# Another step between a norm's statistics and its rows, and maxima taken between two residual steps

### What is the reference?

```python
x = x + _L0_xattn_ref(_layernorm(x), ctx_1024, ctx_1024, ...)   # 16 heads, position bias
x = x + _L0_ffn_ref(_layernorm(x), ...)                         # routed + shared experts
x = x + _L1_xattn_ref(_layernorm(x), ctx_1024, ctx_1024)        # 16 x 16 heads of one token
x = x + _L1_ffn_ref(_layernorm(x), ...)                         # 8 experts, top 2
x = x + _L2_xattn_ref(_layernorm(x), ctx_1024, mask, ...)
x = x + _L2_ffn_ref(_layernorm(x), ...)
x = x + _L3_xattn_ref(_layernorm(x), ctx_1024, ...)
x = x + _L3_ffn_ref(_layernorm(x), ...)                         # 8 experts, top 2
```

### Which lines change?

In the first phase the statistics of both norms (group g's, and those of the previous group's layer-1 query) are taken before either's rows are written; the query's norm gets its own buffers. At the end of the turn the four residual sums stand between statistics and rows of layer 1's output norm. In the third phase the maxima of stream 0's next scores stand between the two streams' residual steps.

```diff
             def phase1(plan, turn, g, prev, last_turn=False):
-                norm(lambda t: xg(g, t), lambda t: XN[:, t, :], 1e-5, 2 * g + 1, "normed")
-                left = Pieces([] if prev is None else layer1_pieces(prev, 2 * prev + 1, prev + 1) + layer1_rows_out(prev, 2 * prev + 2))
+                norm_stats(lambda t: xg(g, t), 1e-5)
+                if prev is not None:
+                    layer1_query_stats(prev)
+                norm_apply(lambda t: xg(g, t), lambda t: XN[:, t, :], 2 * g + 1, "normed")
+                left = Pieces([] if prev is None else layer1_pieces(prev, 2 * prev + 1, prev + 1, ahead=True) + layer1_rows_out(prev, 2 * prev + 2))
...
-                some(L1_FRONT)
+                some(L1_FRONT - 1)
...
-                until("end")
+                until("out_stats")
                 dve.wait_ge(sem("x_biased"), g + 1)
                 for t in range(T):
                     ps, b = full(plan, turn, ("xo", t))
                     tt(xg(g, t), xg(g, t), ps[:, 0:D], ALU.add).then_inc(bank_empty[b], 1)
+                until("end")
...
+            def layer1_query_stats(g):
+                norm_stats(lambda t: xg(g, t), 1e-5, range(T), "_l1", STQ, MVQ, VEQ, times=float(HD))
...
-                pieces += [query_stats, query]
+                pieces += [query] if ahead else [query_stats, query]
...
-                return [out_stats, out_rows, "end"]
+                return [out_stats, "out_stats", out_rows, "end"]
...
                 add_out(0)
+                if following is not None:
+                    maxima(0, "s2", 0)
                 add_out(1)
                 dve.sem_inc(sem("x_done"), 1)
                 if following is not None:
-                    for u in streams:
-                        maxima(0, "s2", u)
+                    maxima(0, "s2", 1)
...
+            def layer1_query_power(g):
+
+                pool.wait_ge(sem("variance_l1"), 2 * g + 1)
+                pool.tensor_tensor(RSQ[:, :], VEQ[:, :], neg_half[:, :], ALU.pow).then_inc(sem("rstd_l1"), 1)
+
             def phase1(plan, turn, g, prev, sent=None):
                 power(2 * g + 1)
                 if prev is not None:
-                    power(2 * prev + 1, "_l1")
+                    layer1_query_power(prev)
```

More of the change, by code:

```diff
@@ L1831, in norm_stats, with norm_apply @@
                     dve.tensor_scalar(VE[:, lo:hi], MV[:, lo:hi, 1], eps, times, ALU.add, ALU.mult).then_inc(sem("variance" + stream), 1)
-            def norm_apply(src, dst, count, last=None, which=range(T), stream=""):
+            def norm_apply(src, dst, count, last=None, which=range(T), stream="", MV=MV, RS=RS):
                 dve.wait_ge(sem("rstd" + stream), count)
@@ L2071, in value_sum, with layer1_pieces @@
                 return dve.tensor_reduce(to, products.rearrange("p (t d h k) -> p t d h k", d=HD, h=4, k=nk).rearrange("p t d h k -> p (t d h) k"), AX, ALU.add)
-            def layer1_pieces(g, powers, shifts, part=range(T)):
+            def layer1_query_stats(g):
+                norm_stats(lambda t: xg(g, t), 1e-5, range(T), "_l1", STQ, MVQ, VEQ, times=float(HD))
+            def layer1_pieces(g, powers, shifts, part=range(T), ahead=False):
                 rows_t = lambda t: xg(g, t)
@@ L2104, in query @@
                 def query():
-                    norm_apply(lambda t: xg(g, t).rearrange("p (b m) -> p b m", b=4), lambda t: rows16(part)[:, :, t - lo, :], powers, None, part, "_l1")
+                    norm_apply(lambda t: xg(g, t).rearrange("p (b m) -> p b m", b=4), lambda t: rows16(part)[:, :, t - lo, :], powers, None, part, "_l1",
+                               *((MVQ, RSQ) if ahead else (MV, RS)))
                     dve.wait_ge(sem("ctx2_loaded"), 32 * (g + 1))
```

### What does the profiler show before the change?

One profiled execution on the slowest core, in us unless ns is written; L12 is line 12 of the kernel. 1 busy time (PEld: TensorE's weight loads), 2 busy tenths in 40 slices (PEclk: granted clock), 3 DMA queues, 4 the chain that ended last, 5 costly groups with the idle time before them and its releaser, 6 DMA issues.

```text
span 1553.8 us, 25598 instructions
## 1 busy us (share of the span) xinstructions
PE 1300.8 (84%) x8174; PEld 1068.0 (69%) x8186; DVE 816.9 (53%) x2266; ACT 447.3 (29%) x1130; POOL 289.3 (19%) x307
## 2 busy tenths in 40 slices
PE   5777597587678988999887777787889999999996
PEld 3554354445466677888766556565789999999996
DVE  2348868879777673222337676576642232232221
ACT  2735237146113241111322332323311111111111
POOL 2010020030110020000333453532331111111111
PEclk9987788688789998999888988888799999999999
DMA  9998050060562586898200110100768888888884
GB/s 337 355 265 190 0 189 24 0 213 0 184 233 99 187 322 233 297 306 298 68 27 14 32 38 27 38 31 3 281 254 291 317 306 326 308 322 312 310 325 141
DMA packets 116318, 291.52 MB, mean 188 GB/s; under 512 B 8192, under 2 KB 90528, under 8 KB 101024
## 3 DMA queue, kind: packets, MB, share of 16 engines
q1 hardware_dynamic: 106032, 273.00, 50.7%
q0 software_dynamic: 10224, 17.77, 4.5%
HBM read 218.84 MB, written 71.90 MB: 187 GB/s over the span
## 4 chain that ended last, share of the span: by engine, by line
PE 52%; issue 18%; DVE 14%; DMA 5%; POOL 5%; ACT 3%; SPq 1%; DVEq 0%; POOLq 0%; ACTq 0%
PE bank L867 48%; DMA work<-in_moe 3%; DVE work L2576 2%; POOL expert_rows_in L2960 2%; DVE stats L1822 2%; DVE extra L2071 1%; ACT work L1501 1%; PE bank L1214 1%; PE bank L966 1%; ACT norm_cols L1641 1%; DVE x_stream L2576 1%; DVE extra L2065 1%; PE bank L1173 1%; POOL rstd L2925 1%; DVE work L1816 1%
## 5 line engine op out<-in xcount | busy, mean ns | idle before, releaser
L867 PE MATMUL bank<-norm_cols,work 128*128 128x128 f32 x3424 | 421.6, 277 | 17.9 <-DMA work<-in_moe 11.1
L867 PEld LDWEIGHTS bank<-norm_cols,work 128*128 128x128 f32 x3424 | 411.1, 193 | 33.3 <-issue 22.1
L1816 DVE TENSOR_TENSOR extra<-bank,span 128x256 f32<-128x256 f32 x202 | 85.2, 424 | 375.6 <-ACT span L1600 375.6
L867 PE MATMUL bank<-work,extra 128*128 128x256 f32 x808 | 208.1, 381 | 0.0
L1600 ACT ACTIVATE span<-bank 128x256 f32<-128x256 f32 x202 | 77.6, 384 | 432.6 <-PE bank L867 432.6
L867 PEld LDWEIGHTS bank<-work,extra 128*128 128x128 f32 x808 | 139.1, 192 | 11.0 <-issue 0.2
L3115 POOL DMA_INDIRECT out_x<-att_rows,slot_token x39 | 60.7, 1557 | 341.6 <-ACT att_rows L1610 296.2
L867 PE MATMUL bank<-norm_cols,weights 128*128 128x128 f32 (+2 forms) x480 | 107.4, 387 | 18.5 <-ACT norm_cols L1641 11.3
L867 PEld LDWEIGHTS bank<-norm_cols,weights 128*128 128x128 f32 x480 | 82.2, 232 | 37.6 <-ACT norm_cols L1641 16.6
L2925 POOL TENSOR_TENSOR rstd<-var_eps,neg_half 128x4 f32<-128x4 f32 x18 | 18.4, 1019 | 467.4 <-DVE var_eps L1829 431.8
L867 PE MATMUL bank<-weights,norm_cols 128*128 128x512 f32 (+1 forms) x192 | 84.4, 586 | 8.3 <-ACT norm_cols L1641 5.5
(11 more groups left out here) (364 smaller groups left out, 1952.3 us busy)
## 6 DMA issues: line engine op xcount, KB each, us to landing
work<-in_moe SPq DMA_DIRECT2D x38, 2048.0 KB, 8.0
work<-in_moe SPq DMA_DIRECT2D x70, 1024.0 KB, 9.3
expert_rows_in<-zero SPq DMA_DIRECT2D x3, 5590.0 KB, 51.8
expert_rows_in<-zero SPq DMA_DIRECT2D x3, 5504.0 KB, 35.9
expert_rows_out<-zero SPq DMA_DIRECT2D x3, 5504.0 KB, 22.5
work<-in_moe SPq DMA_DIRECT2D x31, 512.0 KB, 5.7
weights<-in_moe SPq DMA_DIRECT2D x8, 1024.0 KB, 5.9
att_cols<-expert_rows_in SPq DMA_DIRECT2D x39, 130.0 KB
```

Of the source, the lines that this page charges most:

```text
L867: return pe.matmul(o, l, r, start=a, stop=z)
L1816: return dve.tensor_tensor(o, a, b, op)
```

### What were the times without the change?

| | before |
|---|---|
| median of three runs | 1555.16 us (1553.97 to 1561.32) |
| the profiled execution, its own time | 1555.54 us |
| its span | 1553.8 us |
| TensorE busy | 1300.8 us (84%) |
| VectorE busy | 816.9 us (53%) |
| ScalarE busy | 447.3 us (29%) |
| GpSimd busy | 289.3 us (19%) |
| mean granted clock of TensorE | 0.901 |

### Did it help?

Faster: a run takes 0.55% less time than it did.

| | before | after |
|---|---|---|
| median, 20 runs each | 1556.6 us (1551.88 to 1564.04) | 1551.34 us (1536.54 to 1558.81) |
| the profiled execution, its own time | 1555.54 us | 1548.26 us |
| its span | 1553.8 us | 1546.5 us |
| VectorE busy | 816.9 us | 814.2 us |
| mean granted clock of TensorE | 0.901 | 0.912 |

The ratio of the times over all runs is 0.9945, with a 95% interval from 0.9924 to 0.9966: 8.6 us off (1556.6 x 0.0055), between 5.3 and 11.8. The two medians of the table lie 5.3 us apart, the two means 8.4 us. The runs of one kernel differ by more than that, 12 us before and 22 us after, so differences of a few us are read from the traces, stretch by stretch.

The account below looks back on a forecast made before the run. VectorE was taken to pace the first phase, and stream 0's maxima behind stream 1's residual step to hold the group changes. 1555.2 - 11.5 - 1.4 gave about 1542 us, range 1534 to 1550.

Parts of the forecast that it names:

- 11.5 from the third phase: Three group changes: stream 0's maxima moved earlier bring the first division forward 4.5 us once, about 3.5 at the other two.
- 1.4 from the first: First phase: 2.3 us saved at the head of the second turn, less 0.3 us lost at each of three tails.
- the overlap of stream 0's work with stream 1's residual step: Group changes: ScalarE and TensorE do stream 0 under stream 1's residual step, as half the maxima move 3.9 us earlier.
- its way to a slower end: Third phase: TensorE stays at half clock through both streams, stream 1 ends no earlier, extra costs: 1559 us, chance 0.04.
- The step that failed: Group changes: the first division is held only by stream 1's sums and output rows, gaining 4.5 us once, about 3.5 twice.
- The head of the first phase: Start of a turn: statistics first hide VectorE's two waits of about 1.15 us; 2.3 us, counting in the second turn only.
- The tail: End of a first-phase turn: sums fill 1.13 us, but router's rows come about 0.3 us later, and TensorE passes that on.

### Why was the prediction right in its direction, and where it was not?

The forecast was 1542 us, 13 us off 1555.2: 11.5 from the third phase, 1.4 from the first. The kernel gained 8.6 us (ratio 0.9945, 0.9924 to 0.9966); on the forecast's base of 1555.2 us that ratio is 1546.6 us.

**The main cause.** The gain comes from the third phase, at the three changes of groups. With stream 0's maxima between the two residual steps and nothing else changed, the kernel had a ratio of 0.9939 (0.9915 to 0.9964), 9.5 us off; the first-phase parts alone gave 1.0002 (0.9978 to 1.0027). At a change of groups VectorE ends stream 0's residual step with a variance, and the next group's attention reaches it again when it divides stream 0's weighted values by their sums (the first division). The time from that variance to the first division was 10.2 to 11.4 us in all nine changes seen in three kernels without the early maxima (the kernel before, the one with the first-phase parts alone, the one with only the residual sums moved), 10.86 us in the mean, and 7.3 to 7.6 us, mean 7.37, in the six of the two kernels that take them early and otherwise keep ScalarE's order: 3.5 us at each change.

**What the 3.5 us are made of, and what of it is open.** The prediction counted the overlap of stream 0's work with stream 1's residual step. A second thing plays in, TensorE's clock. Before, TensorE stood 3.2 to 4.4 us for the late maxima and ran at 1.2 GHz for a while behind them: at the second change the product with ctx_cols took 3.62 us, and 1.89 us at 2.4 GHz. A kernel that left the maxima where they were and only gave TensorE the same product once more inside that pause kept full clock at all three changes, needed 8.56 us in the mean, and was 7.2 us faster than the kernel before (ratio 0.9954, 0.9929 to 0.9979). So in the kernel before the clock alone is worth 2.3 of the 3.5 us (10.86 to 8.56), and the overlap adds 1.2 us to that (8.56 to 7.37). From the variance to the same division of stream 1 the mean granted clock was 0.76 to 0.87 in the kernel before, and 1.00 once the pause held work. The Trainium skill, on the page "TensorE: Matmul & The Clock Gate" (section "What's actually happening"), says that "the default state is throttled, and activity releases the throttle"; the traces agree.

These shares depend on which is counted first, as clock and overlap shorten the same wait. In the changed kernel TensorE stands 2.40 us at the second change between the product with ctx_cols and the weighted values. That is more than the 2.0 us that the product and the turning ahead of it took longer at half clock (3.62 against 1.89 us, 0.66 against 0.41 us), so they would not have held the weighted values. At half clock only the weighted values themselves would have been later, by the 0.8 us between their 1.88 us before and 1.10 us after. By this estimate, which lets the half clock last as long as before, the overlap, counted first, has at least 2.7 of the 3.5 us, and the clock at most 0.8. No run had the early maxima at half clock, so the split of the gain stays open. The prediction used the half clock only as its way to a slower end; it was the state before, and the change removed it.

**The step that failed.** The prediction said that ScalarE and TensorE would do all of stream 0 under stream 1's residual step, so that the first division would wait only for stream 1's sums and VectorE's output rows: 3.5, 4.5 and 3.5 us. In the trace it gained 2.6, 4.1 and 2.9. TensorE got as far as the turned probabilities and the next product, and then stood 2.3 to 2.5 us, because ScalarE's program has stream 1's exponentials ahead of the copy of stream 0's probabilities. So stream 0's weighted values still waited for stream 1's maxima. With the copy moved ahead the first division came 1.0, 0.2 and 1.0 us sooner, 6.60, 7.03 and 6.26 us after the variance, where the forecast amounts to 6.7, 6.8 and 6.7; that run's ratio to the kernel before, 0.9944 (0.9918 to 0.9970), cannot resolve so little. At the second change the wait stayed, and the kernel's text offers a second reason for it there, not tried in a run: the weighted values are given the PSUM bank that stream 1's scores still hold. In the changed kernel ScalarE made the copy at 950.44 us at the second change, behind exponentials that had waited 3.50 us for the maxima at 949.28. The Trainium skill, page "PSUM — Partial Sum Buffer" (section "Engine vs sequencer instructions"), has ScalarE's queue as strict first in, first out; the trace agrees.

**The head of the first phase.** Forecast: 2.3 us, in the second turn only. In the trace the way from the turn's first statistics to the first maxima fell from 22.88 to 20.66 us there, as forecast, and in the other turns VectorE waits for TensorE's scores instead: 1.16 us in the third turn. Those turns came at 19.8 and 20.5 us, against 21.0 and 21.4; but with the first-phase parts alone at 21.0 and 21.6, so this is not shown to be the change's. In the whole kernel's time the 2.2 us are not seen. The trace after shows one way in which they shrink: TensorE, at half clock behind its wait at the tail, got its full clock back at 202.3 us, against 202.1 us in the kernel before, and of 2.0 us that the turn was ahead at the tail 0.9 were left a little later. That the same happens in most executions was not shown.

**The tail.** Forecast: 0.3 us lost in each turn, 0.9 in three, as the residual sums delay the router's rows. These rows did end 0.2 us later after the tail's first statistics (4.87 us against 4.65 in the second turn). But TensorE's transposition of the second norm's rows hardly moved: its first weight load came 0.05 to 0.26 us sooner, its first product 0.16 and 0.14 us later in two turns and 0.06 us sooner in the last. Before, that transposition followed the rows, now the router's product, and the two ends lie almost together. With only the residual sums moved the ratio was 0.9991 (0.9967 to 1.0016), which excludes neither a loss of 0.9 us nor none. By the trace the term is about 0.2 us in three turns, not 0.9.

**The size.** The sum was 13 us and 8.6 were measured (5.3 to 11.8). Of the difference, the third phase's first divisions explain 1.9 us (11.5 forecast, 9.6 in the trace), and the first phase's 1.4 us are not seen. The rest, about 1 us, lies within the scatter of the runs.

### What carries over to other kernels?

Before moving a step forward, follow the data it releases through every engine's program order, and through the buffers it needs, up to the instruction that ends the wait: here the next engine's copy stood behind the other stream's work, and took back part of the gain. Ask of every pause of TensorE on the path what it costs in the clock after it, too: here a repeated product that merely filled the pause brought 7.2 us without any overlap. Where an engine waits for the other input anyway, as VectorE for the scores and TensorE for the router's product, removing its own wait moves the wait and not the end.

### What did the runs show of the hardware that was not expected?

Adding matrix products made the kernel faster: with four more 256-column products of 128 x 128 tiles at each change of groups, TensorE's granted clock over the stretch rose to 1.00, from between 0.76 and 0.87, and the first division came 2.3 us sooner in the mean. With pauses of 3.2 to 4.5 us ahead of the turned probabilities the clock fell to half all nine times; in the changed kernel, with at most 0.3 us there and 2.3 to 2.5 us behind the next product, it did not.

Executions of one and the same kernel lay up to 22 us apart, and those with the higher mean clock were in the main the faster ones: 1536.54 us at 0.917 and 1558.81 us at 0.907 are the ends of the kernel after. Between two traces, stretches that the change does not touch can differ by 3 us: from the first maxima to the tail's first statistics the last turn of the first phase took 56.38 us before and 59.12 us after, where the turn before it took 59.41 and 59.11. The granted clock over these stretches was 0.85 and 0.82 in the last turn, 0.80 and 0.82 in the one before it; what sets it there was not tried.
